# Weighing and summing routed expert rows on TensorE instead of VectorE and ScalarE, in the stage that combines a mixture of experts and normalises

## The chip, the cores and the metric

The kernel runs on one core of one Trainium2 chip. The metric is the device time of one execution in microseconds (us). The kernel before was run three times: 3461.42, 3462.2 and 3469.5 us, median 3462.2 us. All times of instructions come from one profiled execution, counted from the start of its span.

## The reference, cut to what matters

The program is two graph layers, each followed by a mixture of experts, with a residual added after each of the four. The part around the change, shortened:

```python
x = x + L0_gnn(layernorm(x), edges, ...)            # attention over 100,000 edges, 6250 nodes, width 256
# first mixture of experts: 8 experts, each row goes to its top 2, weights w by softmax
y = sum over the row's two experts e of  w[e] * (gelu(xn @ W1[e] + b1[e]) @ W2[e] + b2[e])
x = x + y                                           # <- the sum that the change rewrites
xn = layernorm(x)                                   # plain: (x - mean) / sqrt(var + eps)
e = edge_attr @ W_edge + b_edge                     # second graph layer
msg = relu(xn[src] + e)                             # gathers rows of xn (+ b_edge) by edge
```

## The kernel before, in words

Rows (nodes) are held in 49 tiles of 128 rows by 256 features; `mem.X` keeps all of x in SBUF, one row a partition. The experts' stage gathers each expert's rows, computes, and scatters every result row to `y_table` in DRAM, so that each node has its two expert rows side by side there (w = 0 and w = 1). The weights of the two rows are in `m.w12`, one scalar a partition, tile and w.

The change is within `phase_combine_norm`, which runs once, between the first mixture's experts and the edge messages. It works through nine blocks of 2, 5, 7, 7, 7, 7, 7, 4 and 3 tiles (`SIZES`), numbered 0 to 8 here. The order on each engine is the order of the code, and engines wait for one another through semaphores:

- SyncE loads a block's expert rows to one of three buffers `rows` (L2000) and stores the finished normalised tiles to `xn_table` (L2006). One queue holds both in order: the load of block n+3, then the store of block n.
- VectorE, for block n: X += w0 * row0, a tile at a time (L2039); X += the weighed row1, whole block (L2043, `combine`); `bn_stats` a tile (L2048) and seven small operations on [128, tiles] values up to the variance (L2050 to L2056); the bias addition of block n-1 (L2066, `add_bias`); then, once ScalarE has the root, the reciprocal and minus mean times reciprocal (L2060, L2061, `norms`).
- ScalarE: multiplies row1 by w1 in place (L2087, `weigh`), one block ahead; the root of the variance (L2092); and, after `norms`, x * rstd - mean * rstd, a tile at a time (L2096). Its program is weigh(0), then for each n: weigh(n+1), root(n), normalise(n).
- TensorE has no work in this stage. It ended the experts' products just before, and begins on the edge messages after it.

The edge messages' stage (`phase_edge_messages`) begins when this stage has stored everything: GpSimd then gathers rows of `xn_table` (L2202).

Of the kernel before, what the change touches and what calls it, by code (L numbers as in the profile page):

```python
# [4 lines left out]
fp32 = mybir.dt.float32  # L5
# [4 lines left out]
ALU = mybir.AluOpType  # L10
ACT = mybir.ActivationFunctionType
AX = mybir.AxisListType

P = 128
N = 6250
D = 256
# [36 lines left out]
RT = 7  # L53
# [20 lines left out]
def new_semaphore(nc, mem, ctx, name):  # L74
    s = ctx.enter_context(nc.semaphore(name))
    mem.used.setdefault(mem.stage, []).append(s)
    return s
# [7 lines left out]
def clear_earlier(eng, mem, last):  # L85

    for name in [n for n in mem.used if n <= last]:
        for s in mem.used.pop(name):
            eng.sem_clear(s)
# [1879 lines left out]
def phase_combine_norm(nc, mem, m, xn, bias_ap, table):  # L1969

    mem.stage += 1


    BUFS = 3
    SIZES = (2, 5, 7, 7, 7, 7, 7, 4, 3)
    BLOCKS = [(sum(SIZES[:n]), nt) for n, nt in enumerate(SIZES)]
    STEPS = len(BLOCKS)
    with ExitStack() as ctx:
        sb = lambda n, s: ctx.enter_context(nc.sbuf_tensor(f"cn_{n}", s, fp32))
        sem = lambda n: new_semaphore(nc, mem, ctx, f"cn_{n}")  # L1980
        rows = sb("rows", [P, BUFS, RT, 2, D])
        bias = sb("bias", [P, D])
        stats = sb("stats", [P, RT, 6])
        row_sum, row_diff, row_m2, var, std = (sb(n, [P, RT]) for n in ("row_sum", "row_diff", "row_m2", "var", "std"))
        minus = sb("minus", [P, NT])
        line, weighed, taken, var_ready, rooted = sem("line"), sem("weighed"), sem("taken"), sem("var_ready"), sem("rooted")
        normed, scaled, biased, bias_in, stored = sem("normed"), sem("scaled"), sem("biased"), sem("bias_in"), sem("stored")
        rows_in = [sem(f"rows_in{s}") for s in range(BUFS)]
        block = ctx.enter_context(nc.Block(no_gpsimd_drain=True))
        tiles_of = lambda n: slice(BLOCKS[n][0], sum(BLOCKS[n]))  # L1990
        row_of = lambda tensor, n: tensor[:, 0:BLOCKS[n][1]]

        @block.sync
        def _(sp):
            def load(n):
                if n >= BUFS:
                    sp.wait_ge(taken, n - BUFS + 1)
                t0, nt = BLOCKS[n]
                at = t0 * P * 2
                sp.dma_start(rows[:, n % BUFS, 0:nt, :, :].rearrange("p t w f -> p t (w f)"),  # L2000
                             mem.y_table[at:at + nt * P * 2, :].rearrange("(t p w) f -> p t (w f)", p=P, w=2)).then_inc(rows_in[n % BUFS], 16)

            def store(n):
                sp.wait_ge(biased, n + 1)
                t0, nt = BLOCKS[n]
                sp.dma_start(table[t0 * P:(t0 + nt) * P, :].rearrange("(t p) f -> p t f", p=P),  # L2006
                             xn[:, tiles_of(n), 0:D]).then_inc(stored, 16)

            load(0)
            sp.dma_start(bias[:, :], bias_ap.partition_broadcast(P)).then_inc(bias_in, 16)  # L2010
            for n in range(1, BUFS):
                load(n)
            for n in range(STEPS):
                if n + BUFS < STEPS:
                    load(n + BUFS)
                store(n)
            sp.wait_ge(stored, 16 * STEPS)

        @block.gpsimd
        def _(pool):  # L2020
            clear_earlier(pool, mem, mem.stage - 1)

        @block.vector
        def _(dve):
            v = nc.vector
            n_line = [0]

            def then(ins):

                ins.then_inc(line, 1)  # L2030
                n_line[0] += 1
                dve.wait_ge(line, n_line[0])

            def combine(n):
                s = n % BUFS
                dve.wait_ge(rows_in[s], 16 * (n // BUFS + 1))
                for j in range(BLOCKS[n][1]):
                    t = BLOCKS[n][0] + j
                    ins = v.scalar_tensor_tensor(mem.X[:, t, :], rows[:, s, j, 0, :], m.w12[:, t, 0:1], mem.X[:, t, :],  # L2039
                                                 op0=ALU.mult, op1=ALU.add)  # L2040
                then(ins)
                dve.wait_ge(weighed, n + 1)
                v.tensor_tensor(mem.X[:, tiles_of(n), :], mem.X[:, tiles_of(n), :], rows[:, s, 0:BLOCKS[n][1], 1, :], ALU.add).then_inc(taken, 1)  # L2043
                dve.wait_ge(taken, n + 1)

            def row_stats(n):
                for j in range(BLOCKS[n][1]):
                    ins = v.bn_stats(stats[:, j, :], mem.X[:, BLOCKS[n][0] + j, :])  # L2048
                then(ins)
                v.tensor_tensor(row_of(row_sum, n), stats[:, 0:BLOCKS[n][1], 1], stats[:, 0:BLOCKS[n][1], 4], ALU.add)  # L2050
                v.tensor_tensor(row_of(row_diff, n), stats[:, 0:BLOCKS[n][1], 1], stats[:, 0:BLOCKS[n][1], 4], ALU.subtract)
                then(v.tensor_tensor(row_of(row_m2, n), stats[:, 0:BLOCKS[n][1], 2], stats[:, 0:BLOCKS[n][1], 5], ALU.add))
                v.tensor_scalar(mem.mean[:, tiles_of(n)], row_of(row_sum, n), 0.5, None, ALU.mult)
                then(v.scalar_tensor_tensor(row_of(row_diff, n), row_of(row_diff, n), 0.25, row_of(row_diff, n), op0=ALU.mult, op1=ALU.mult))
                then(v.scalar_tensor_tensor(row_of(var, n), row_of(row_m2, n), 1.0 / D, row_of(row_diff, n), op0=ALU.mult, op1=ALU.add))
                v.tensor_scalar(row_of(var, n), row_of(var, n), EPS, None, ALU.add).then_inc(var_ready, 1)  # L2056

            def norms(n):
                dve.wait_ge(rooted, n + 1)
                then(v.reciprocal(mem.rstd[:, tiles_of(n)], row_of(std, n)))  # L2060
                v.scalar_tensor_tensor(minus[:, tiles_of(n)], mem.mean[:, tiles_of(n)], -1.0, mem.rstd[:, tiles_of(n)],  # L2061
                                       op0=ALU.mult, op1=ALU.mult).then_inc(normed, 1)

            def add_bias(n):
                dve.wait_ge(scaled, n + 1)
                v.tensor_tensor(xn[:, tiles_of(n), 0:D], xn[:, tiles_of(n), 0:D],  # L2066
                                bias[:, :].unsqueeze(1).to_broadcast([P, BLOCKS[n][1], D]), ALU.add).then_inc(biased, 1)

            for n in range(STEPS):
                combine(n)  # L2070
                row_stats(n)
                if n == 0:
                    dve.wait_ge(bias_in, 16)
                else:
                    add_bias(n - 1)
                norms(n)
            add_bias(STEPS - 1)
            dve.wait_ge(biased, STEPS)

        @block.scalar  # L2080
        def _(act):
            def weigh(n):
                s = n % BUFS
                act.wait_ge(rows_in[s], 16 * (n // BUFS + 1))
                for j in range(BLOCKS[n][1]):
                    t = BLOCKS[n][0] + j
                    ins = nc.scalar.activation(rows[:, s, j, 1, :], rows[:, s, j, 1, :], ACT.Copy, scale=m.w12[:, t, 1:2])  # L2087
                ins.then_inc(weighed, 1)

            def normalize(n):  # L2090
                act.wait_ge(var_ready, n + 1)
                nc.scalar.activation(row_of(std, n), row_of(var, n), ACT.Sqrt).then_inc(rooted, 1)  # L2092
                act.wait_ge(normed, n + 1)
                for j in range(BLOCKS[n][1]):
                    t = BLOCKS[n][0] + j
                    ins = nc.scalar.activation(xn[:, t, 0:D], mem.X[:, t, :], ACT.Identity,  # L2096
                                               bias=minus[:, t:t + 1], scale=mem.rstd[:, t:t + 1])
                ins.then_inc(scaled, 1)

            weigh(0)  # L2100
            for n in range(STEPS):
                if n + 1 < STEPS:
                    weigh(n + 1)
                normalize(n)


def sparse_moe(nc, mem, a, m, src, out=None):
# [495 lines left out]
```

## Time and profile before

| | |
|---|---|
| median of three runs | 3462.2 us |
| span of the profiled execution (its own time is the same to the digit shown) | 3462.2 us |
| TensorE matmul busy, weight loads busy | 72%, 58% |
| VectorE, ScalarE, GpSimd busy | 46%, 38%, 55% |
| the stage of the change: first rows landed to last bias addition | 1713.34 to 1797.55 us, 84.2 us |
| VectorE busy within it, in a block of seven tiles | 10.26 of 10.50 us |

Busy shares over the whole span say little here, since the stages have different limits. Of the 3462 us the stage of the change takes 84, and only its own rows tell what the change can move. A timeline row gives the start, the time from the first start to the last end of the merged instructions, the engine, the line, the tensors, and in brackets how long the engine was idle before and who ended that.

### The profile page before, as it was taken

To read this page: it belongs to the slowest core of one execution; us is meant where nothing else is said; L and a number is where in the kernel's file an instruction comes from. 1 tells how busy PE (TensorE), PEld (TensorE's weight loads), DVE (VectorE), ACT (ScalarE), POOL (GpSimd) and SP (SyncE) were. 2 spreads that over 40 slices of the span, in tenths; PEclk is the share of its full clock that TensorE was granted. 3 is DMA by queue.
4 is the path that set the end of the run, shared out by engine and by line. 5 is a ranking of instruction groups with operands and counts; after the bars stand their busy time and mean duration, and the time that the engine had idled before them with its cause. 6 is when DMAs were issued, how large, how long until landed. Compare 5 with 4: busy or idle time off the path is not lost. (4 is left out here: it accounts for less than half of the span.)

```text
span 3462.2 us, 51174 instructions
## 1 busy us (share of the span) xinstructions
PE 2496.0 (72%) x12468; PEld 1997.4 (58%) x12469; DVE 1593.5 (46%) x3496; ACT 1320.4 (38%) x2875; POOL 1896.4 (55%) x2005
## 2 busy tenths in 40 slices
PE   5366666766666537999618888888887878649993
PEld 4244444544444436888507777777676744437772
DVE  5366666666666850111284444444444454621115
ACT  5444444444444324344343323323333224624441
POOL 0577777777775372222117777777777710653331
PEclk9688787787888658999859999999999989769996
DMA  5455555555553352222365555555555410432236
GB/s 155 131 141 145 139 140 140 145 139 140 145 139 101 110 211 87 85 78 82 120 204 155 159 156 155 159 153 159 153 158 159 144 30 2 147 128 87 86 86 253
DMA packets 319925, 459.47 MB, mean 133 GB/s; under 512 B 56729, under 2 KB 213962, under 8 KB 319498
## 3 DMA queue, kind: packets, MB, share of 16 engines
q0 software_dynamic: 94560, 261.75, 25.3%
q1 hardware_dynamic: 212888, 180.18, 17.6%
q10 hardware_dynamic: 12276, 15.62, 1.3%
q14 instruction: 167, 1.37, 0.1%
q8 instruction: 34, 0.56, 0.1%
HBM read 376.96 MB, written 80.39 MB: 132 GB/s over the span
## 5 line engine op out<-in xcount | busy, mean ns | idle before, releaser
L603 POOL DMA_INDIRECT room<-h_table,src_idx x784 | 749.5, 956 | 351.4 <-issue 238.6
L2202 POOL DMA_INDIRECT em_msg<-xn_table,src_idx x784 | 749.0, 955 | 332.8 <-issue 238.5
L1113 PE MATMUL at_ps<-room,at_member 128*128 128x264 f32 x1568 | 491.6, 468 | 65.2 <-DVE room L969 59.7
L2278 PE MATMUL em_pse<-em_We,em_attr_t 128*128 128x256 f32 x1552 | 399.1, 416 | 157.6 <-DVE em_msg L2226 157.6
L2226 DVE TENSOR_TENSOR em_msg<-em_pse,em_msg 128x1024 f32<-128x1024 f32 x196 | 230.9, 1219 | 552.7 <-DMA em_msg<-xn_table,src_idx 552.7
L2331 ACT ACTIVATE em_msg<-em_msg 128x1024 f32<-128x1024 f32 x196 | 207.2, 1057 | 684.6 <-DVE em_msg L2226 677.4
L2278 PEld LDWEIGHTS em_pse<-em_We,em_attr_t 128*128 128x128 f32 x1552 | 314.3, 207 | 226.5 <-DVE em_msg L2226 172.5
L1113 PEld LDWEIGHTS at_ps<-room,at_member 128*128 128x128 f32 x1568 | 339.7, 228 | 145.7 <-DVE room L969 78.5
L2285 PE MATMUL em_psa<-em_msg,em_member 128*128 128x256 f32 x1584 | 361.0, 382 | 4.5 <-DVE acc L2236 4.5
L2285 PEld LDWEIGHTS em_psa<-em_msg,em_member 128*128 128x128 f32 x1584 | 303.8, 192 | 45.8 <-DVE acc L2236 4.9
L1823 POOL DMA_INDIRECT y_table<-room,m0e_dest x104 | 99.3, 955 | 298.2 <-DVE room L1844 282.7
L969 DVE TENSOR_TENSOR room<-room,at_psw 128x1024 f32<-128x1024 f32 x196 | 236.6, 1208 | 0.5 <-issue 0.5
L1185 ACT ACTIVATE at_apart<-iota_row,key_e 128x128 bf16<-128x128 f32 x784 | 233.6, 386 | 0.2 <-issue 0.2
L1823 POOL DMA_INDIRECT y_table<-room,m1e_dest x102 | 97.8, 959 | 224.4 <-DVE room L1844 207.6
L1081 PE MATMUL at_pst<-ident,at_score 128*128 128x128 f32 x49 | 22.9, 468 | 261.1 <-DVE at_score L896 261.1
L1867 PE MATMUL m0e_psh<-room,acc 128*128 128x256 f32 x832 | 190.1, 382 | 4.1 <-issue 4.1
L1877 PE MATMUL m0e_psy<-m0e_w,acc 128*128 128x256 f32 x832 | 188.2, 380 | 0.0
L1903 ACT ACTIVATE acc<-m0e_psh,m_b 128x256 f32<-128x256 f32 x208 | 98.5, 473 | 219.3 <-PE m0e_psh L1867 219.3
L2267 PE MATMUL em_pst<-ident,em_attr 128*128 128x128 f32 x784 | 103.2, 275 | 101.2 <-DMA em_attr<-in_edge_attr_dram 101.2
L1867 PEld LDWEIGHTS m0e_psh<-room,acc 128*128 128x128 f32 x832 | 154.5, 192 | 31.4 <-issue 4.5
L1903 ACT ACTIVATE acc<-m1e_psh,m_b 128x256 f32<-128x256 f32 x204 | 96.6, 473 | 180.1 <-PE m1e_psh L1867 180.1
L1877 PEld LDWEIGHTS m0e_psy<-m0e_w,acc 128*128 128x128 f32 x832 | 154.4, 191 | 18.5
(403 smaller groups left out, 3833.4 us busy)
## 6 DMA issues: line engine op xcount, KB each, us to landing
em_attr<-in_edge_attr_dram SPq DMA_DIRECT2D x97, 512.0 KB, 4.1
room<-x_sorted SPq DMA_DIRECT2D x105, 258.0 KB, 2.7
at_dst_row<-dst_flat SPq DMA_DIRECT2D x98, 256.0 KB, 4.0
room<-h_table,src_idx POOLq DMA_INDIRECT x784
at_resets<-reset_flat SPq DMA_DIRECT2D x784, 8.0 KB
em_msg<-xn_table,src_idx POOLq DMA_INDIRECT x784, 2.8
room<-in_x_dram SPq DMA_DIRECT2D x12, 896.0 KB, 10.5
cn_rows<-y_table SPq DMA_DIRECT2D x5, 1792.0 KB, 10.2
```

Of the source, the lines that this page charges most:

```text
L603: pool.indirect_dma_start(msg[:, s, j, :], None, mem.h_table[:, :], bass.IndirectOffsetOnAxis(ap=mem.src_idx[:, c:c + 1].bitcast(u32), axi ...
L969: nc.vector.tensor_tensor(part[:, :, 0:HD], part[:, :, 0:HD], of_part.unsqueeze(2).to_broadcast([P, HC * HEADS, HD]), ALU.mult).then_inc(m ...
L1113: ins = nc.tensor.matmul(sums[which], member[which][:, j, :], msg[:, s, c, :], start=(j == 0), stop=(j == CB - 1))
L1185: ins = nc.scalar.activation(apart[p][:, j, :], mem.iota_row[:, :], ACT.Abs, bias=col(mem.key_e, b * CB + j), scale=-1.0)
L1823: pool.indirect_dma_start(mem.y_table[:, :], bass.IndirectOffsetOnAxis(ap=dest[:, j:j + 1].bitcast(u32), axis=0), y[:, j, :], None).then_i ...
L1867: ins = nc.tensor.matmul(ps_h[:, (l * HB + b) % 2, 0:EN], W[l][:, e, k, b * P:(b + 1) * P], src_t[:, k, :], start=(k == 0), stop=(k == kb ...
L1877: ins = nc.tensor.matmul(ps_y[:, j % 2, 0:D], hT[hiddens - 1][:, k, j * P:(j + 1) * P], W[hiddens][:, e, k, :], start=(k == 0), stop=(k == ...
L2202: pool.indirect_dma_start(msg[:, s, j, :], None, mem.xn_table[:, :], bass.IndirectOffsetOnAxis(ap=mem.src_idx[:, c:c + 1].bitcast(u32), ax ...
L2226: nc.vector.tensor_tensor(msg[:, s, half, :], ps_e[h][:, :, :], msg[:, s, half, :], ALU.add)\
L2278: ins = nc.tensor.matmul(ps_e[h][:, j, :], attr_t[:, s % 2, c * P:(c + 1) * P], We[:, :], start=True, stop=True)
L2285: ins = nc.tensor.matmul(ps_a[:, bank, 0:D], marks[:, j, :], msg[:, s, j, :], start=(j == 0), stop=(j == CB - 1))
L2331: nc.scalar.activation(msg[:, s, half, :], msg[:, s, half, :], ACT.Relu).then_inc(relu_done, 1)
```

## The change

ScalarE no longer weighs expert rows. It makes diagonal matrices: for each tile and each of the two rows, `ident * w` (128 x 128) into `scales`, two blocks deep. TensorE, which was idle, multiplies: diagonal 0 times row0, plus diagonal 1 times row1, accumulated in PSUM, two matmuls a tile. VectorE's `combine` becomes one addition of a block's PSUM sums to X; its scalar-times-row additions are gone. The buffers `rows` come free when TensorE has read them (`summed`) instead of when VectorE has. ScalarE's order becomes: a root of a zero (which makes the table of the root load there), tiles of blocks 0 and 1, then for each n: root(n), normalise(n), tiles of block n+2. TensorE takes a block when its diagonals are ready, its rows have landed and VectorE has taken the sums two blocks earlier.

```diff
+        table_set = sb("table_set", [P, 1])
+        scales = sb("scales", [P, 2, RT, 2, P])
+        ps_s = [ctx.enter_context(nc.psum_tensor(f"cn_pss{s}", [P, RT + 1, D], fp32)) for s in range(2)]
...
             def load(n):
                 if n >= BUFS:
-                    sp.wait_ge(taken, n - BUFS + 1)
+                    sp.wait_ge(summed, n - BUFS + 1)
...
             def combine(n):
-                s = n % BUFS
-                dve.wait_ge(rows_in[s], 16 * (n // BUFS + 1))
-                for j in range(BLOCKS[n][1]):
-                    t = BLOCKS[n][0] + j
-                    ins = v.scalar_tensor_tensor(mem.X[:, t, :], rows[:, s, j, 0, :], m.w12[:, t, 0:1], mem.X[:, t, :],
-                                                 op0=ALU.mult, op1=ALU.add)
-                then(ins)
-                dve.wait_ge(weighed, n + 1)
-                v.tensor_tensor(mem.X[:, tiles_of(n), :], mem.X[:, tiles_of(n), :], rows[:, s, 0:BLOCKS[n][1], 1, :], ALU.add).then_inc(taken, 1)
+                dve.wait_ge(summed, n + 1)
+                v.tensor_tensor(mem.X[:, tiles_of(n), :], mem.X[:, tiles_of(n), :], ps_s[n % 2][:, 0:BLOCKS[n][1], :],
+                                ALU.add).then_inc(taken, 1)
                 dve.wait_ge(taken, n + 1)
...
+        @block.tensor
+        def _(pe):
+            for n in range(STEPS):
+                s = n % BUFS
+                pe.wait_ge(scales_ready, n + 1)
+                pe.wait_ge(rows_in[s], 16 * (n // BUFS + 1))
+                if n >= 2:
+                    pe.wait_ge(taken, n - 1)
+                for j in range(BLOCKS[n][1]):
+                    for w in range(2):
+                        ins = nc.tensor.matmul(ps_s[n % 2][:, j, :], scales[:, n % 2, j, w, :], rows[:, s, j, w, :],
+                                               start=(w == 0), stop=(w == 1))
+                ins.then_inc(summed, 1)
+
         @block.scalar
         def _(act):
-            def weigh(n):
-                s = n % BUFS
-                act.wait_ge(rows_in[s], 16 * (n // BUFS + 1))
+            def scale_tiles(n):
+                if n >= 2:
+                    act.wait_ge(summed, n - 1)
                 for j in range(BLOCKS[n][1]):
                     t = BLOCKS[n][0] + j
-                    ins = nc.scalar.activation(rows[:, s, j, 1, :], rows[:, s, j, 1, :], ACT.Copy, scale=m.w12[:, t, 1:2])
-                ins.then_inc(weighed, 1)
+                    for w in range(2):
+                        ins = nc.scalar.activation(scales[:, n % 2, j, w, :], mem.ident[:, :], ACT.Copy, scale=m.w12[:, t, w:w + 1])
+                ins.then_inc(scales_ready, 1)
...
-            weigh(0)
+            nc.scalar.activation(table_set[:, :], mem.zeros[:, 0:1], ACT.Sqrt)
+            scale_tiles(0)
+            scale_tiles(1)
             for n in range(STEPS):
-                if n + 1 < STEPS:
-                    weigh(n + 1)
                 normalize(n)
+                if n + 2 < STEPS:
+                    scale_tiles(n + 2)
```

ScalarE at the beginning of the stage, before: `cn_rows` are the expert rows, `cn_std` the roots, `acc` the normalised rows.

```order
L2087 ACTIVATE cn_rows<-cn_rows,m_w 128x256 x7
L2092 ACT_TABLE_LOAD
L2092 ACTIVATE cn_std<-cn_var 128x2
L2096 ACTIVATE acc<-room,cn_minus,rstd 128x256 x2
L2087 ACTIVATE cn_rows<-cn_rows,m_w 128x256 x7
L2092 ACTIVATE cn_std<-cn_var 128x5
L2096 ACTIVATE acc<-room,cn_minus,rstd 128x256 x5
```

The same place now (`cn_scales` are the diagonals; the line numbers are those of the changed kernel):

```order
L2113 ACT_TABLE_LOAD
L2113 ACTIVATE cn_table<-zeros 128x1
L2100 ACTIVATE cn_scales<-ident,m_w 128x128 x14
L2105 ACTIVATE cn_std<-cn_var 128x2
L2109 ACTIVATE acc<-room,cn_minus,rstd 128x256 x2
L2100 ACTIVATE cn_scales<-ident,m_w 128x128 x14
L2105 ACTIVATE cn_std<-cn_var 128x5
L2109 ACTIVATE acc<-room,cn_minus,rstd 128x256 x5
```

The table load and the diagonals of blocks 0 and 1 (4 + 10 instructions) stand ahead of the first root; the work between one normalisation and the next root is now 14 diagonals for a block that is two ahead, where it was seven weighings for a block one ahead.

VectorE from the norms of block 1 to the statistics of block 2, before (`room` is X):

```order
L2066 TENSOR_TENSOR acc<-acc,cn_bias 128x2x256
L2060 RECIPROCAL rstd<-cn_std 128x5
L2061 SCALAR_TENSOR_TENSOR cn_minus<-mean,rstd 128x5
L2039 SCALAR_TENSOR_TENSOR room<-cn_rows,m_w,room 128x256 x7
L2043 TENSOR_TENSOR room<-room,cn_rows 128x1792
```

And now (`cn_pss` is the PSUM tensor that TensorE fills):

```order
L2064 TENSOR_TENSOR acc<-acc,cn_bias 128x2x256
L2058 RECIPROCAL rstd<-cn_std 128x5
L2059 SCALAR_TENSOR_TENSOR cn_minus<-mean,rstd 128x5
L2040 TENSOR_TENSOR room<-room,cn_pss 128x1792
L2046 BN_STATS cn_stats<-room 128x6 x7
```

The seven scalar-times-row additions are gone; the block addition reads PSUM and waits for TensorE. On TensorE 98 matmuls of 128 x 256 (L2088) stand where there was nothing.

## Rows read from the trace of the kernel before

**Rows 1.** Busy us by engine, clock, DMA in three stretches; the first line names the columns.
```profile
core 0: us, PE busy (x) PEld busy (x) DVE busy (x) ACT busy (x) POOL busy (x), PEclk, DMA share, GB/s
1714.00:1722.00 8.00, 0.00 (x0) 0.00 (x0) 2.53 (x11) 3.83 (x8) 0.00 (x0) 0.50 1.02 393
...
1739.50:1750.00 10.50, 0.00 (x0) 0.00 (x0) 10.26 (x26) 6.55 (x15) 0.00 (x0) 0.50 0.76 237
...
2796.00:2802.00 6.00, 5.75 (x14) 4.60 (x15) 0.19 (x1) 0.00 (x0) 0.00 (x0) 0.50 0.00 0
```

**Rows 2.** Timeline of block 3, VectorE and ScalarE: start, us, engine, line, tensors.
```profile
1739.52 2.85 DVE L2039 SCALAR_TENSOR_TENSOR room<-cn_rows,m_w,room 128x256 f32<-128x256 f32 x7
1739.64 3.55 ACT L2096 ACTIVATE acc<-room,cn_minus,rstd 128x256 f32<-128x256 f32 x7 [1.50 <-DVE cn_minus L2061]
1742.41 2.02 DVE L2043 TENSOR_TENSOR room<-room,cn_rows 128x1792 f32<-128x1792 f32 x1
1749.74 0.19 DVE L2060 RECIPROCAL rstd<-cn_std 128x7 f32<-128x7 f32 x1
1750.05 2.85 DVE L2039 SCALAR_TENSOR_TENSOR room<-cn_rows,m_w,room 128x256 f32<-128x256 f32 x7
1750.17 3.55 ACT L2096 ACTIVATE acc<-room,cn_minus,rstd 128x256 f32<-128x256 f32 x7 [2.03 <-DVE cn_minus L2061]
```

**Rows 3.** Timeline of the stage's beginning, blocks 0 to 2.
```profile
1713.34 0.88 DVE L2039 SCALAR_TENSOR_TENSOR room<-cn_rows,m_w,room 128x256 f32<-128x256 f32 x2 [8.18 <-DMA cn_rows<-y_table]
...
1714.35 0.69 DVE L2043 TENSOR_TENSOR room<-room,cn_rows 128x512 f32<-128x512 f32 x1
...
1716.66 0.17 DVE L2056 TENSOR_SCALAR cn_var<-cn_var 128x2 f32<-128x2 f32 x1
1718.33 2.10 ACT L2087 ACTIVATE cn_rows<-cn_rows,m_w 128x256 f32<-128x256 f32 x5 [4.09 <-DMA cn_rows<-y_table]
1720.45 1.28 ACT L2092 ACT_TABLE_LOAD   x1
1721.75 0.20 ACT L2092 ACTIVATE cn_std<-cn_var 128x2 f32<-128x2 f32 x1
1722.05 0.17 DVE L2060 RECIPROCAL rstd<-cn_std 128x2 f32<-128x2 f32 x1 [5.22 <-ACT cn_std L2092]
...
1722.45 1.09 ACT L2096 ACTIVATE acc<-room,cn_minus,rstd 128x256 f32<-128x256 f32 x2 [0.50 <-DVE cn_minus L2061]
1723.45 2.89 ACT L2087 ACTIVATE cn_rows<-cn_rows,m_w 128x256 f32<-128x256 f32 x7
1724.43 1.49 DVE L2043 TENSOR_TENSOR room<-room,cn_rows 128x1280 f32<-128x1280 f32 x1
...
1729.64 2.56 ACT L2096 ACTIVATE acc<-room,cn_minus,rstd 128x256 f32<-128x256 f32 x5 [0.68 <-DVE cn_minus L2061]
...
1732.41 2.02 DVE L2043 TENSOR_TENSOR room<-room,cn_rows 128x1792 f32<-128x1792 f32 x1
```

**Rows 4.** Timeline of TensorE: bursts of 16 matmuls of 128x256 f32.
```profile
1809.39 3.62 PE L2294 MATMUL em_pse<-em_We,em_attr_t 128*128 128x256 f32 x16
...
1816.57 5.10 PE L2278 MATMUL em_pse<-em_We,em_attr_t 128*128 128x256 f32 x16 [2.68 <-DVE em_msg L2226]
...
2796.25 6.76 PE L2285 MATMUL em_psa<-em_msg,em_member 128*128 128x256 f32 x16 [4.45 <-DVE acc L2236]
```

**Rows 5.** Timeline of ScalarE in the attention stage: a 128x128 activation with one pointer operand.
```profile
902.20 4.76 ACT L1185 ACTIVATE at_apart<-iota_row,key_e 128x128 bf16<-128x128 f32 x16
```

**Rows 6.** The page's groups by line: VectorE adding a PSUM tensor to an SBUF tensor.
```profile
L969 DVE TENSOR_TENSOR room<-room,at_psw 128x1024 f32<-128x1024 f32 x196 | 236.6, 1208 | 0.5 <-issue 0.5
```

**Rows 7.** Timeline of the stage's end and the next stage's first gather.
```profile
1781.76 3.55 ACT L2096 ACTIVATE acc<-room,cn_minus,rstd 128x256 f32<-128x256 f32 x7 [2.03 <-DVE cn_minus L2061]
...
1790.45 0.96 DVE L2043 TENSOR_TENSOR room<-room,cn_rows 128x768 f32<-128x768 f32 x1
...
1794.98 1.58 ACT L2096 ACTIVATE acc<-room,cn_minus,rstd 128x256 f32<-128x256 f32 x3 [1.21 <-DVE cn_minus L2061]
...
1796.59 0.96 DVE L2066 TENSOR_TENSOR acc<-acc,cn_bias 128x768 f32<-128x768 f32 x1 [1.65 <-ACT acc L2096]
...
1801.16 0.99 POOL L2202 DMA_INDIRECT em_msg<-xn_table,src_idx  x1 [94.26 <-POOLq L1978]
```

More of the change, by code:

```diff
@@ L1985, in phase_combine_norm @@
         minus = sb("minus", [P, NT])
-        line, weighed, taken, var_ready, rooted = sem("line"), sem("weighed"), sem("taken"), sem("var_ready"), sem("rooted")
+        table_set = sb("table_set", [P, 1])
+        scales = sb("scales", [P, 2, RT, 2, P])
+        ps_s = [ctx.enter_context(nc.psum_tensor(f"cn_pss{s}", [P, RT + 1, D], fp32)) for s in range(2)]
+        line, scales_ready, summed = sem("line"), sem("scales_ready"), sem("summed")
+        taken, var_ready, rooted = sem("taken"), sem("var_ready"), sem("rooted")
         normed, scaled, biased, bias_in, stored = sem("normed"), sem("scaled"), sem("biased"), sem("bias_in"), sem("stored")
```

## The prediction

> **What bounds the kernel now.** The page's busy shares were read first and put aside: the change touches one stage of 84 us out of 3462, so its bound has to come from that stage. The table of stretches comes next. In a block of seven tiles VectorE is busy for 10.26 of 10.50 us, ScalarE for 6.55, TensorE not at all, its clock stands at 0.50 (1.2 GHz), and DMA has a share of 0.76 [rows 1]. So the steady part is VectorE's. The timeline of one block then shows the period: from one normalisation on ScalarE to the next, 1739.64 to 1750.17, is 10.53 us; VectorE's scalar-times-row additions (L2039) hold 2.89 of it, from 1739.52 to the block addition at 1742.41 [rows 2]. ScalarE waits 2.03 us for VectorE inside that period [rows 2]. The beginning differs. There VectorE waits 8.18 us for rows, and later 5.22 us for ScalarE, which weighed block 1 first (its rows came at 1718.33) and then loaded the root's table for 1.28 us before it could take the root of block 0 [rows 3].
>
> **What goes.** L2039 goes: 2.89 us in each seven-tile block. If VectorE stayed the bound, the change would be worth this everywhere; whether it stays is the question. The 5.22 us wait at the beginning goes too, since ScalarE's first root now waits for nothing but its variance.
>
> **What costs nothing.** The block addition reads PSUM instead of SBUF: 1024 elements of that form take 1.208 us [rows 6], by scale 2.11 for 1792, where 2.02 stands now [rows 2]; between -0.1 and +0.1, taken as 0. The table load and the diagonals of blocks 0 and 1 (14 instructions) need 1.28 + 4.2 us. The first four are wanted at 1713.34 and the other ten at 1718.33, behind VectorE's 8.18 us of idle time and ScalarE's own wait for rows [rows 3]; a stage begun late on ScalarE would uncover them, at most 1 us. Loads now wait for TensorE's sums, but they still sit on SyncE behind the store of an earlier block, and their rows are wanted two blocks, about 21 us, later; with a DMA share of 0.76 over 10.50 us a block needs 8 us of DMA, under the forecast's period of 10.5.
>
> **What is added, and its price.** A diagonal is a 128x128 activation with one pointer operand. Sixteen of such shape took 4.76 us, 0.2975 each [rows 5]; 14 take 4.17. The other end is the price of the 128x256 weighing, 2.89 us for seven, 0.413 each [rows 3]. I take the first, whose shape is the same. A burst of 16 matmuls of 128x256 took 3.62 us at full clock (0.226 each), 6.76 in a stretch that shows 0.50 throughout (0.423 each), and 5.10 after 2.68 us of idle time [rows 1, 4]. For a block's 14, taking two off at either price: 3.17, 5.91 and 4.65. TensorE stands at 0.50 when the stage begins, and would be idle for some 5 us between two bursts; the 6.76 stood behind 4.45 us of idle time, and the 5.10 shows that the clock can come back within a burst. I take 5.3, between 4.65 and 5.91.
>
> **The new wait.** ScalarE's order makes a loop over two blocks. The normalisation of block n is followed by the diagonals of block n+2; these release TensorE's burst n+2; that releases VectorE's addition n+2; and from there VectorE runs, with the statistics, the other block's bias addition, the root and the norms, to the normalisation of block n+2. Behind VectorE's waiting addition are queued the statistics and the bias addition of the block before, and the store waits for the latter. In numbers: seven normalisations at 0.49 us (3.55 for seven less 1.58 for three, over four [rows 7]) 3.45; diagonals 4.17; hand-over to TensorE and its first weight load 0.25; the burst 5.3; hand-over 0.05; from the block addition to the normalisation 7.76 (1742.41 to 1750.17 [rows 2]). Both hand-overs are estimates; rows 3 show 0.10 from the end of a root to the reciprocal that waits for it, so four of them on the path may be 0.6 too dear or 1 too cheap. Sum 20.98 us for two blocks, against 2 x 10.53 = 21.06. The loop breaks even at a burst of 5.4 us. So the 2.89 us leave VectorE and come back as its wait for TensorE; in the steady part nothing is won.
>
> **The sum, by the starts of the normalisations of blocks 0, 2, 4, 6, 8, which are one chain.**
> Block 0: rows at 1713.34, plus 0.25, plus four matmuls at the low clock 1.9 (four at 0.423 and 0.2 of drain, an estimate), 0.05, then 3.21 (addition to variance, 1714.35 to 1716.66, 2.31; 0.20 to the root; 0.70 from root to normalisation, 1721.75 to 1722.45): 1718.75 against 1722.45, 3.70 earlier [rows 3].
> Block 2: two normalisations 0.98, 4.17, 0.25, 5.3, 0.05, and 7.23 (1732.41 to 1739.64 [rows 2, 3]): 1736.73 against 1739.64, 2.91 earlier. VectorE must have done block 1 by then: rows at 1718.33, 0.25, ten matmuls 4.4, then 5.21 (1724.43 to 1729.64) gives 1728.2, in time for the addition at 1729.5 [rows 3].
> Blocks 4 and 6: 2 x 20.98, so 1778.69 against 1781.76, 3.07 earlier [rows 7].
> Block 8: 3.45, six diagonals 1.79, 0.25, six matmuls 2.7, 0.05, and 4.53 (1790.45 to 1794.98): 1791.46 against 1794.98, 3.5 earlier [rows 7]. The last bias addition, the store and the next stage's first gather (1801.16) follow at the same distances.
> The profiled execution took 3462.2 us, which is also the median of the runs: 3462.2 - 3.5 = **3458.7 us**. Nearly all of it is the wait for the root's table and the weighing ahead of it; moving the arithmetic itself gives nothing.
>
> **Rivals.**
> 1. Every burst runs wholly at 1.2 GHz, 5.91 us: three bursts of 14 on the chain, 0.61 each, 1.8 us less gain: 3460.5. For it: 6.76 for 16 behind 4.45 us of idle time [rows 4]; against it, the 5.10. The Trainium skill, TensorE: Matmul & The Clock Gate, section Loop structure matters more than you think, says that a loop which waits between bursts lets TensorE go cold and so runs its matmuls cold; by that rule this rival holds.
> 2. Bursts keep the full clock, 3.17 us: three times 2.13, and 2.0 in the small bursts of blocks 0 and 8: 8.4 more gain, 3450.3. Against it: the clock is at 0.50 all through the stage [rows 1], and fell in shorter gaps than these [rows 4].
> 3. VectorE stays the bound: 1.6 us at block 1 and 42 tiles of 0.41 us (2.85 for seven) after it, 18.7 in all, 3443.5. For it: 10.26 of 10.50 us busy [rows 1]. Against it: the loop above, which needs 18.9 us for two blocks even at the full clock, while VectorE alone would need 15.3; and 8 us of DMA a block, over its 7.6.
> 4. The other side, slower: ScalarE's diagonals cost as much as a weighing, 0.413 us. On the chain stand 3 x 14 + 6 = 48 of them, 0.116 more each, 5.5 us: 3462.2 - 3.5 + 5.5 = 3464.2. It decides from 0.37 us a diagonal. For it: same engine, same function, same pointer operand as L2087; against it: half the columns, and rows 5.
>
> **How the numbers follow.** Forecast 0.60, rival 1 0.16, rival 2 0.09, rival 3 0.03, rival 4 0.08, something unseen 0.04. About what a measurement of this kernel can tell from no change is 0.3%, 10.4 us; the three runs before lie 8 us apart. Forecast, rivals 1 and 4 lie within it, rivals 2 and 3 beyond it on the fast side: faster 0.12, within 0.84, slower 0.04, which is left to what is unseen, as it would need 1.5 us more in each of nine blocks. The range reaches down to rival 2 and up to rivals 4 and 1 together (3466): 3450 to 3467.
>
> **What would show it.** Right: ScalarE's root of block 0 follows its variance within 0.3 us, and the first normalisation stands near 1718.8; 14 diagonals take 4.2 us; bursts of 14 take 4.7 to 5.9, with the clock between 0.5 and 1; VectorE waits 1 to 5 us for TensorE ahead of each seven-tile addition; the period stays near 10.5. Wrong: bursts of 3.2, a period near 9.4 or even 7.6, diagonals of 0.4, a block addition clearly over 2.1 us, or loads that VectorE or TensorE wait for after block 2.

## The result, and the profile after

Eight runs of the changed kernel have a median of 3474.59 us, against 3464.17 us for the kernel before in eight runs: a ratio of 1.003, 95% interval 1.002 to 1.004. Forecast were 3458.7 us and a range of 3450 to 3467. The profiled execution's span is 3470.7 us, against 3462.2. The stage, from its first load's issue to the end of its last bias addition, took 94.1 us (1709.07 to 1803.22) instead of 88.7. (The 84.2 us given further up for the kernel before are counted from the landing of the first rows instead.)

The stretches of blocks 3 and 4 on ScalarE, after; columns as in [rows 1]:

```profile
core 0: us, PE busy (x) PEld busy (x) DVE busy (x) ACT busy (x) POOL busy (x), PEclk, DMA share, GB/s
1739.30:1751.90 12.60, 9.80 (x34) 7.86 (x33) 7.52 (x18) 7.76 (x22) 0.00 (x0) 0.80 0.63 198
1751.90:1762.70 10.80, 6.12 (x21) 4.79 (x21) 7.52 (x18) 7.84 (x22) 0.00 (x0) 0.78 0.79 255
```

VectorE's busy time fell from 10.26 to 7.52 us a block, as it should; the blocks took 12.7 and 10.8 us instead of 10.5. No engine is full. The waits of the stage, after (who <- for whom: us in total, times, longest):

```profile
DVE room L2040 <- PE cn_pss L2088: 38.4, 9, 11.9
PEld cn_pss L2088 <- ACT cn_scales L2100: 25.8, 7, 5.1
PE cn_pss L2088 <- ACT cn_scales L2100: 23.0, 7, 4.7
ACT cn_std L2105 <- DVE cn_var L2054: 22.4, 8, 5.0
```

VectorE waits for TensorE, TensorE for ScalarE, ScalarE for VectorE: the three stand in one line. Its beginning, as a timeline, which answers to [rows 3]:

```profile
1709.08 1.28 ACT L2113 ACT_TABLE_LOAD   x1 [6.52 <-PEq L1760]
1710.37 0.20 ACT L2113 ACTIVATE cn_table<-zeros 128x1 f32<-128x1 f32 x1
1710.48 4.18 ACT L2100 ACTIVATE cn_scales<-ident,m_w 128x128 f32<-128x128 f32 x14
...
1717.19 0.69 DVE L2040 TENSOR_TENSOR room<-room,cn_pss 128x512 f32<-128x512 f32 x1 [11.86 <-PE cn_pss L2088]
...
1720.02 0.17 DVE L2058 RECIPROCAL rstd<-cn_std 128x2 f32<-128x2 f32 x1 [0.34 <-ACT cn_std L2105]
...
1720.41 1.09 ACT L2109 ACTIVATE acc<-room,cn_minus,rstd 128x256 f32<-128x256 f32 x2 [0.50 <-DVE cn_minus L2059]
```

And TensorE's bursts in this stage, after:

```profile
1713.40 3.75 PE L2088 MATMUL cn_pss<-cn_rows,cn_scales 128*128 128x256 f32 x8 [8.53 <-DMA cn_rows<-y_table]
1718.25 4.55 PE L2088 MATMUL cn_pss<-cn_rows,cn_scales 128*128 128x256 f32 x20 [1.09 <-DMA cn_rows<-y_table]
1725.64 6.31 PE L2088 MATMUL cn_pss<-cn_rows,cn_scales 128*128 128x256 f32 x28 [2.84 <-ACT cn_scales L2100]
1734.76 9.34 PE L2088 MATMUL cn_pss<-cn_rows,cn_scales 128*128 128x256 f32 x28 [2.81 <-ACT cn_scales L2100]
1746.91 8.00 PE L2088 MATMUL cn_pss<-cn_rows,cn_scales 128*128 128x256 f32 x28 [2.80 <-ACT cn_scales L2100]
1759.59 8.88 PE L2088 MATMUL cn_pss<-cn_rows,cn_scales 128*128 128x256 f32 x28 [4.68 <-ACT cn_scales L2100]
1770.39 8.00 PE L2088 MATMUL cn_pss<-cn_rows,cn_scales 128*128 128x256 f32 x28 [1.92 <-ACT cn_scales L2100]
...
1791.54 4.54 PE L2088 MATMUL cn_pss<-cn_rows,cn_scales 128*128 128x256 f32 x12 [4.10 <-ACT cn_scales L2100]
```

Here is the miss, in the counts. A block of seven tiles has 14 matmuls in the program, and 28 in the trace; two tiles have 4, and 8 in the trace. A 128x256 matmul of f32 operands is two records on TensorE here. The rows of [rows 4], read in the prediction as bursts of 16 matmuls, were bursts of 8. The profile's page of the kernel before could have told it:

```profile
L2278 PE MATMUL em_pse<-em_We,em_attr_t 128*128 128x256 f32 x1552 | 399.1, 416 | 157.6 <-DVE em_msg L2226 157.6
...
L2267 PE MATMUL em_pst<-ident,em_attr 128*128 128x128 f32 x784 | 103.2, 275 | 101.2 <-DMA em_attr<-in_edge_attr_dram 101.2
```

L2278 is reached for 97 batches of 8 chunks (98 batches of 1024 edges, the first is at L2294): 776 calls, 1552 records. The transposes of the same chunks are 784 records for 784 calls.

The end of the stage, which answers to [rows 7]:

```profile
1786.19 3.55 ACT L2109 ACTIVATE acc<-room,cn_minus,rstd 128x256 f32<-128x256 f32 x7 [2.03 <-DVE cn_minus L2059]
...
1800.64 1.58 ACT L2109 ACTIVATE acc<-room,cn_minus,rstd 128x256 f32<-128x256 f32 x3 [1.21 <-DVE cn_minus L2059]
...
1802.26 0.96 DVE L2064 TENSOR_TENSOR acc<-acc,cn_bias 128x768 f32<-128x768 f32 x1 [1.65 <-ACT acc L2109]
...
1806.83 1.00 POOL L2217 DMA_INDIRECT em_msg<-xn_table,src_idx  x1 [99.73 <-POOLq L1978]
```

Theory A, tested below: a block's diagonals, its burst of 28 records and VectorE's work stand in a loop of 15.7 us plus the burst over two blocks, and the burst has twice the records that were priced. One lap of the loop, from the normalisation of block 2 to that of block 4, with the burst at 1746.91 above:

```profile
1739.22 3.55 ACT L2109 ACTIVATE acc<-room,cn_minus,rstd 128x256 f32<-128x256 f32 x7 [1.50 <-DVE cn_minus L2059]
1742.67 4.18 ACT L2100 ACTIVATE cn_scales<-ident,m_w 128x128 f32<-128x128 f32 x14
1754.94 2.02 DVE L2040 TENSOR_TENSOR room<-room,cn_pss 128x1792 f32<-128x1792 f32 x1 [3.08 <-PE cn_pss L2088]
1762.70 3.55 ACT L2109 ACTIVATE acc<-room,cn_minus,rstd 128x256 f32<-128x256 f32 x7 [2.03 <-DVE cn_minus L2059]
```

The lap takes 23.48 us, of which the burst is 8.00. The other 15.48 are the forecast's 15.7 with a shorter hand-over to TensorE.

### The profile page after: what moved, and what is told of

The parts are those of the page before. It is cut to its first block and busy times, and to the rows that moved or that the text cites. A ratio compares the mean times of both kernels' runs of the same rounds, so it can differ in the third digit from the quotient of the medians.

```text
span 3470.7 us, 51568 instructions
## 1 busy us (share of the span) xinstructions
PE 2553.2 (74%) x12664; PEld 2037.0 (59%) x12665; DVE 1574.5 (45%) x3447; ACT 1330.1 (38%) x2925; POOL 1898.5 (55%) x2005
## 5 line engine op out<-in xcount | busy, mean ns | idle before, releaser
L1081 PEld LDWEIGHTS at_pst<-ident,at_score 128*128 128x128 f32 x49 | 8.7, 178 | 262.4 <-DVE at_score L896 262.4
```

## The experiments

"Stage" is always first load issued to end of the last bias addition, in the one profiled execution of each kernel.

**Half of TensorE's work.** The second row is left out of the sum.

```diff
-                    for w in range(2):
-                        ins = nc.tensor.matmul(ps_s[n % 2][:, j, :], scales[:, n % 2, j, w, :], rows[:, s, j, w, :],
-                                               start=(w == 0), stop=(w == 1))
+                    ins = nc.tensor.matmul(ps_s[n % 2][:, j, :], scales[:, n % 2, j, 0, :], rows[:, s, j, 0, :],
+                                           start=True, stop=True)
```

> The changed kernel with one matmul a tile instead of two (the second row of each node is left out of the sum); ScalarE still makes both diagonals. Stage length means from the first load's issue to the end of the last bias addition: 88.7 us before, 94.2 in the changed kernel. Theory A (each f32 matmul is two records on TensorE, so a block's 14 matmuls are 28 records, and the loop over two blocks is 15.7 us plus a burst of 6.3 to 12): a burst of 14 records, 3.2 to 6.2 us, stage 83.6 to 86.4, near 84.8, so about 9 us less than the changed kernel. Rival B (the loop is held by ScalarE's order and its waits, TensorE's length is covered): stage stays within 1.5 us of 94.2. Rival C (the time is lost outside of the stage): the stage shortens but the total stays over 3470.

Stage 84.3 us, ratio to the kernel before 1.0009 (1.0000 to 1.0018). TensorE's bursts in it:

```profile
1730.07 5.08 PE L2087 MATMUL cn_pss<-cn_rows,cn_scales 128*128 128x256 f32 x14 [0.53 <-ACT cn_scales L2099]
1741.49 6.19 PE L2087 MATMUL cn_pss<-cn_rows,cn_scales 128*128 128x256 f32 x14 [6.33 <-ACT cn_scales L2099]
1750.11 4.97 PE L2087 MATMUL cn_pss<-cn_rows,cn_scales 128*128 128x256 f32 x14 [2.43 <-ACT cn_scales L2099]
```

Theory A holds: with seven calls, 14 records, the bursts of seven tiles are 4.9 to 6.2 us, near the 4.65 to 5.91 that the prediction had priced for 14 calls, and the stage is 4.4 us shorter than before, where 3.5 had been forecast. Rival B falls. The total moved less (8 us below the changed kernel's first median, which is under rival C's 3470, and 2.6 above the kernel before). This kernel's x differs from here on, so its second mixture may route other rows, and only its stage is read.

**Half of ScalarE's diagonals.** One diagonal a tile serves both matmuls, so the second row is weighed by the first row's weight.

```diff
-                        ins = nc.tensor.matmul(ps_s[n % 2][:, j, :], scales[:, n % 2, j, w, :], rows[:, s, j, w, :],
+                        ins = nc.tensor.matmul(ps_s[n % 2][:, j, :], scales[:, n % 2, j, 0, :], rows[:, s, j, w, :],
                                                start=(w == 0), stop=(w == 1))
...
-                    for w in range(2):
-                        ins = nc.scalar.activation(scales[:, n % 2, j, w, :], mem.ident[:, :], ACT.Copy, scale=m.w12[:, t, w:w + 1])
+                    ins = nc.scalar.activation(scales[:, n % 2, j, 0, :], mem.ident[:, :], ACT.Copy, scale=m.w12[:, t, 0:1])
```

> The changed kernel with one diagonal a tile, used for both matmuls (the second row gets the first row's weight). Stage length 94.2 us in the changed kernel. Theory A: the loop loses 2.05 us of ScalarE's 4.17 and keeps its bursts of 28 records: about 1 us less in each of five blocks and half of that in the small ones, stage 84.5 to 90.5, near 87.5. Rival B (the loop is held by ScalarE): about 2 us less in each block, stage near 83. Rival D (only TensorE counts, ScalarE is covered): stage within 1.5 us of 94.2.

Stage 84.2 us, ratio to the kernel before 1.0008 (0.9999 to 1.0018): the stage is 10 us below the changed kernel's, more than theory A's 7 and a little outside its bounds. Rival D falls. Rival B's 83 is nearer than theory A's 87.5, and it is the half matmuls above that exclude B. Four of the five bursts of 28 records show why A was exceeded:

```profile
1732.91 6.31 PE L2088 MATMUL cn_pss<-cn_rows,cn_scales 128*128 128x256 f32 x28 [0.54 <-ACT cn_scales L2099]
1742.29 8.00 PE L2088 MATMUL cn_pss<-cn_rows,cn_scales 128*128 128x256 f32 x28 [3.07 <-ACT cn_scales L2099]
1752.13 6.31 PE L2088 MATMUL cn_pss<-cn_rows,cn_scales 128*128 128x256 f32 x28 [1.84 <-ACT cn_scales L2099]
...
1771.88 6.31 PE L2088 MATMUL cn_pss<-cn_rows,cn_scales 128*128 128x256 f32 x28 [0.28 <-ACT cn_scales L2099]
```

Three are at the full clock's 6.31, behind idle times of 0.3 to 1.8 us; the fifth took 7.87. So TensorE's own part became shorter too: the five take 34.8 us, against 40.5 in the changed kernel.

The lap from the normalisation of block 2 (1746.49) to that of block 4 (1766.23) fits theory A's loop. It is 19.74 us: the 15.48 of the changed kernel, less 2.04 for seven diagonals (4.18 against 2.14 us), plus the burst of 6.31, are 19.75.

**Three sets of diagonals**, so that TensorE has its weights a block earlier. Nothing is left out of the result; the diff is shortened to its main lines.

```diff
-        scales = sb("scales", [P, 2, RT, 2, P])
+        scales = sb("scales", [P, 3, RT, 2, P])
...
-                if n + 2 < STEPS:
-                    scale_tiles(n + 2)
+                if n + 3 < STEPS:
+                    scale_tiles(n + 3)
```

> The changed kernel with three sets of diagonals instead of two: ScalarE makes the diagonals of block n+3 after the normalisation of block n, so that TensorE has its weights a block early. Same work, nothing left out. Theory A (what costs is that diagonals, burst and VectorE's work stand in one line over two blocks): the line is broken, the period falls from 11.9 to about 9 us a block, VectorE's waits for TensorE fall from 38 us to some 20, stage 74 to 78, total 16 to 20 us below the changed kernel and 8 to 12 below the kernel before. Rival E (TensorE's bursts alone are too long for any order): period stays over 11, stage over 90. Rival C (lost outside of the stage): total over 3465 even with a short stage.

Stage 76.3 us, ratio 0.9979 (0.9970 to 0.9988), median 3456.2 against 3463.82: by its interval it is faster than the kernel before, by 7.6 us. VectorE's block additions in it:

```profile
1738.89 2.01 DVE L2040 TENSOR_TENSOR room<-room,cn_pss 128x1792 f32<-128x1792 f32 x1
...
1747.10 2.01 DVE L2040 TENSOR_TENSOR room<-room,cn_pss 128x1792 f32<-128x1792 f32 x1
...
1755.31 2.01 DVE L2040 TENSOR_TENSOR room<-room,cn_pss 128x1792 f32<-128x1792 f32 x1
...
1767.00 2.02 DVE L2040 TENSOR_TENSOR room<-room,cn_pss 128x1792 f32<-128x1792 f32 x1 [3.97 <-PE cn_pss L2088]
```

The period is 8.21 us where the line is broken, with the same records on every engine, and VectorE's waits for TensorE fell from 38.4 to 19.8 us; rivals C and E fall. One wait is left behind the stage's beginning, at block 6. The stage became 12.4 us shorter than that of the kernel before, the total 7.6. Run again, beside the next version:

> Three sets of diagonals once more, beside the version with earlier loads: stage 75 to 78, total 7 to 9 us below the kernel before if the 4 us that its first total lacked (stage 12.4 us shorter, median 7.6) stay, 12 below if they were chance.

Stage 74.3, median 3456.95 against 3468.34, ratio 0.9969 (0.9958 to 0.9980): 11.4 us. The stage is 14.3 us shorter this time, so the total lacks some 3 us of the stage's gain, after 4.7 in the first run. That this is chance is not shown; where it may lie is looked at further down.

**Three sets, and loads one store earlier on SyncE.**

```diff
-            for n in range(1, BUFS):
+            for n in range(1, BUFS + 1):
                 load(n)
             for n in range(STEPS):
-                if n + BUFS < STEPS:
-                    load(n + BUFS)
+                if n + BUFS + 1 < STEPS:
+                    load(n + BUFS + 1)
                 store(n)
```

> Three sets of diagonals, and each load of expert rows issued one store earlier on SyncE (load of block n+4, then store of block n). With three sets alone, TensorE sat idle 3.3 us ahead of block 5 and 2.8 us ahead of block 6 with its diagonals long made, and VectorE waited 3.97 us at block 6. Theory: the rows came late, since their load stood behind the store of an earlier block; that wait of 3.97 us goes, the period is 8.2 us throughout, stage 72 to 73.5 against 76.3, total 3 to 4 us below three sets alone. Rival (TensorE waited for PSUM, that is for VectorE): stage 75.5 to 77.

Stage 71.8 us, median 3453.3 against 3468.34 (five runs), ratio 0.9965 (0.9951 to 0.9978). This is the lowest median of all versions, but its interval overlaps that of three sets alone (0.9958 to 0.9980), so the 3.65 us between their medians are not shown to be the loads'. The block addition at the place of the wait:

```profile
1750.07 0.20 DVE L2058 RECIPROCAL rstd<-cn_std 128x7 f32<-128x7 f32 x1 [0.48 <-ACT cn_std L2105]
...
1750.39 2.01 DVE L2040 TENSOR_TENSOR room<-room,cn_pss 128x1792 f32<-128x1792 f32 x1
...
1758.01 2.01 DVE L2040 TENSOR_TENSOR room<-room,cn_pss 128x1792 f32<-128x1792 f32 x1
```

VectorE no longer waits for TensorE there: the rows had come late, behind a store, and the rival falls. The period is 8.21 us (1742.18 to 1750.39) where ScalarE makes 14 diagonals between two roots, and VectorE then waits 0.48 us for the root; it is 7.62, VectorE alone, in the block where ScalarE makes only eight.

**The kernel before with the root ahead.** The part of the forecast gain that has nothing to do with TensorE.

```diff
+            nc.scalar.activation(table_set[:, :], mem.zeros[:, 0:1], ACT.Sqrt)
             weigh(0)
-            for n in range(STEPS):
+            normalize(0)
+            weigh(1)
+            for n in range(1, STEPS):
```

> The kernel before with the root's table loaded at the stage's beginning and the first root and normalisation put ahead of the weighing of block 1; VectorE still does the sums. Theory: the 5.22 us wait of VectorE for the first root goes, block 1's rows and their weighing are next (weighing ends near 1720.7 instead of VectorE's block addition at 1724.43), so 3.7 us less in the stage: 85.0 against 88.7, total 3460.5 against 3464.2 median. Rival: the wait is hidden anyway by the landing of later rows, stage within 1 us of 88.7.

Stage 85.2 us, median 3459.78 against 3463.82, ratio 0.9991 (0.9982 to 1.0000). In its beginning VectorE waits 0.34 us for the first root, where it had waited 5.22 [rows 3]:

```profile
1717.50 0.17 DVE L2061 RECIPROCAL rstd<-cn_std 128x2 f32<-128x2 f32 x1 [0.34 <-ACT cn_std L2093]
...
1721.09 1.49 DVE L2044 TENSOR_TENSOR room<-room,cn_rows 128x1280 f32<-128x1280 f32 x1 [0.56 <-ACT cn_rows L2088]
```

The 3.5 us of the stage are the forecast's whole gain, and the table load and the order at the beginning bring it without TensorE. The total's interval reaches up to no change, so a gain in the total is not shown.

**The clock.** Two versions give TensorE records to fill its gaps, eight or five extra matmuls (identity with the bias row) after each burst. With five the diff has `range(5)`.

```diff
                 ins.then_inc(summed, 1)
+                if 1 <= n < STEPS - 1:
+                    pe.wait_ge(taken, n)
+                    if n == 1:
+                        pe.wait_ge(bias_in, 16)
+                    for _k in range(8):
+                        nc.tensor.matmul(ps_s[(n + 1) % 2][:, RT, :], mem.ident[:, :], bias[:, :], start=True, stop=True)
```

> The changed kernel with eight more matmuls (identity with the bias row, into the unused eighth tile of the other PSUM buffer) after each burst, so that TensorE has work in its gaps. Theory A, its clock part: bursts of 28 records at 6.3 us, where they are 6.3 to 9.3 now; period (15.7 + 6.3)/2 = 11.0 instead of 11.9; stage 87 to 91 instead of 94.2, total 3 to 7 us below the changed kernel. Rival (the extra records hold up the next burst by as much as the clock gives): stage 93 to 96.

> The changed kernel with five more matmuls (ten records) after each burst instead of eight, 2.2 us at full clock, where the gaps were 2.8 to 4.8 us, so that they end before the next burst's diagonals are made. Clock part of theory A: most bursts of 28 at 6.3 us and none held up, period about 11.0, stage 87 to 91 against 94.1 and 95.6. Rival (the clock falls in the rest of the gap all the same, or the clock is not what the stage waits for): stage 93 to 96, bursts of 8 us and more.

Stages 94.8 and 95.0 us, ratios 1.0018 (1.0009 to 1.0027) and 1.0042 (1.0029 to 1.0056): nothing gained. With five:

```profile
1738.59 2.32 PE L2096 MATMUL cn_pss<-cn_bias,ident 128*128 128x256 f32 x10
1744.58 8.00 PE L2088 MATMUL cn_pss<-cn_rows,cn_scales 128*128 128x256 f32 x28 [3.66 <-ACT cn_scales L2106]
1752.41 2.32 PE L2096 MATMUL cn_pss<-cn_bias,ident 128*128 128x256 f32 x10
1754.57 6.21 PE L2088 MATMUL cn_pss<-cn_rows,cn_scales 128*128 128x256 f32 x28
```

Where a gap of 3.66 us was left, the burst took 8.00 as it did without; where none was left, it took 6.21 and began right behind the extra records, which may have held it up. The chain that the forecast follows, that of the even blocks, was not helped: its bursts of blocks 2, 4 and 6 took 6.31, 8.00 and 8.57 us with five and 6.21, 8.00 and 8.00 with eight, against 6.31, 8.00 to 8.78 and 8.00 to 8.59 in the three profiles of the changed kernel. So these runs don't test what a full clock on that chain would give. What the clock adds to these bursts does go into the stage: in the two repeats below they are 1.4 us longer in sum than in the first profile, and so are the stages (95.6 and 95.5 against 94.1). At the full clock's 6.31 the two would be 3.4 us shorter than in the first profile (twice 1.69), an estimate that no run here tests.

**What lies outside of the stage.** The medians lay 10.4 us apart, the stages 5.5. Three kernels ask whether the rest is the change's: the changed kernel again, twice; the kernel before with 98 matmuls on TensorE that nobody waits for; and the kernel before with a longer stage.

> The changed kernel once more. Its stage was 5.5 us longer than before in the first profiles (94.2 against 88.7) while the medians lay 10.4 apart. Theory A with bursts of 28 records and a clock that moves between its levels gives a stage of 93 to 98 us by where the changes of the clock fall; median then 3469 to 3472 if nothing else grows, 3474 to 3476 if some 5 us outside of the stage are the change's too.

> The changed kernel a third time, for the spread of its stage (94.1 and 95.6 so far) and of its distance to the kernel before (10.4 and 8.7 us): stage 93 to 98, distance 6 to 11 us.

Stages 95.6 and 95.5; medians 3477.04 against 3468.33, ratio 1.0025 (1.0016 to 1.0034), and 3476.99 against 3468.34, 1.0023 (1.0012 to 1.0034).

```diff
+        @block.tensor
+        def _(pe):
+            pe.wait_ge(bias_in, 16)
+            for n in range(STEPS):
+                if n >= 1:
+                    pe.wait_ge(taken, n)
+                for j in range(2 * BLOCKS[n][1]):
+                    nc.tensor.matmul(ps_d[:, 0, :], mem.ident[:, :], bias[:, :], start=True, stop=True)
```

> The kernel before, with TensorE given the same 98 matmuls in this stage, of the identity with the bias row, into a PSUM tensor that nobody reads and nobody waits for. Stage as before, 88.7 within 0.5 us. If the extra 5 us outside of the stage come with TensorE's longer program or its activity there: total 4 to 6 us over the kernel before (3468 to 3470). If they come with the stage's length or with chance: within 1.5 us of the kernel before.

Stage 88.5, ratio 0.9993 (0.9984 to 1.0002): TensorE's program and activity cost nothing where nobody waits for them.

```diff
+            for j in range(22):
+                v.bn_stats(pad[:, j, :], mem.X[:, j, :])
             add_bias(STEPS - 1)
```

> The kernel before with 22 more statistics operations on VectorE ahead of the last bias addition, written to a tensor that nobody reads: stage longer by 22 x 0.33 less the 1.65 us that VectorE waits there anyway, about 5.6 us (94.3). If the rest of the kernel only shifts: total 3469 to 3470. If the rest grows when the stage is later: 3473 to 3475.

Stage 94.1, median 3473.72 against 3468.33, ratio 1.0015 (1.0006 to 1.0024): 5.4 us in the stage, 5.4 in the total. The rest only shifts. So of the 8.7 to 10.4 us between the changed kernel and the kernel before, 5.5 to 6.9 stand in the stage. The other 2 to 5 are not explained.

Part of them may be chance: in the two repeats the stage's 6.9 and 6.8 us lie within the total's interval. But the profiles speak against chance alone. From the next stage's first gather to the end of the span, the four profiles of kernels that sum on VectorE (the kernel before and its three variants) show 1657.6 to 1661.0 us, and all ten of kernels that sum on TensorE 1661.1 to 1665.8; the nearest two are 0.1 us apart, the means 4.1. So a part that belongs to the change seems to stand behind the stage, and it has the size of what both runs of three sets lacked. TensorE's extra program does not bring it (1657.6 with the 98 matmuls that nobody waits for), nor does a longer stage (1658.5). Its cause is not shown.

## Why the prediction was wrong

The step that failed is the price of a burst. It took the x16 of [rows 4] for 16 matmuls, where they are 8 calls of two records, and so gave a block's 14 matmuls 4.65 to 5.91 us. They took 6.31 to 9.34, on the chain of the even blocks 6.31, 8.00 and 8.00. The form of the loop and its break-even, at 5.4 us, stood; with the true burst the same sum comes out on the other side. The Trainium skill, FP8 and Floating Point Precision, section TensorE Precision Notes, says that true FP32 goes through the array in four passes; 4 x 256 columns at 2.4 GHz would be 427 ns a matmul, an estimate from that page. The trace agrees: a call is two records, 0.216 us apart at the full clock, 0.43 us together, and 14 calls took 6.31 us.

Term by term, on the chain of the even blocks:

| step | forecast | measured |
|---|---|---|
| first root behind its variance, table load and diagonals covered | within 0.3 us, covered | VectorE waits 0.34 for the root; load at 1709.08, covered |
| 14 diagonals | 4.17 | 4.18 |
| hand-over to TensorE | 0.25 | 0.06 (diagonals of block 4 end at 1746.85, burst at 1746.91) |
| burst of two tiles | 1.9 | 3.75 |
| **burst of seven tiles** | **5.3** | **6.31, 8.00, 8.00 (blocks 2, 4, 6)** |
| burst of three tiles | 2.7 | 4.54 |
| block addition out of PSUM, seven tiles | 2.0 | 2.02 |
| block addition to normalisation | 7.76 | 7.76 (1754.94 to 1762.70) |

Block 0 was normalised at 1720.41, 2.0 us earlier than before instead of 3.7; block 6 at 1786.19 against 1781.76, 4.4 later instead of 3.1 earlier; block 8 at 1800.64 against 1794.98, 5.7 later instead of 3.5 earlier. The gain at the beginning was real, and the laps behind it gave it back and more. The one term accounts for the miss in the stage: the five bursts of the chain took 10.1 us more than was priced (1.85, 1.01, 2.70, 2.70 and 1.84), the shorter hand-overs gave back about 0.9, and the last normalisation stands 9.2 us behind its forecast (1800.64 against 1791.46). The total missed its forecast by 15.9 us; of the other 6.7, 2.0 lie between the two medians of the kernel before (3462.2 and 3464.17), and the rest is the unexplained part, where the forecast let everything behind the stage follow unchanged.

The rivals: none was this one. Rival 4, the slower one, looked for the price in ScalarE's diagonals, and that price was right at 0.30 us. Rival 3 had VectorE as the bound in view; three sets of diagonals with earlier loads come near it, with a period of 8.21, and reach its 7.6 only in a block with fewer diagonals. Rival 1's rule, that bursts between waits run cold (the Trainium skill, TensorE: Matmul & The Clock Gate, section Loop structure matters more than you think), half agrees: 28 records wholly at 1.2 GHz would be 11.8 us by 0.423 each, an estimate, and the longest burst took 9.34, so the clock rose within bursts, as forecast. Of the 14-record bursts above one did run wholly low, 6.19 us behind 6.33 of idle time.

In the stage the sign came from one mis-sized term. The range was left by it too: the stage's 5.5 us more, added to either median of the kernel before, are over 3467, without the unexplained part. A chance of 0.04 for slower was too low because every case stood on the same count.

## What to carry to other kernels

Before a row's price is used, divide its count by the calls that the program makes; one call may be several records, here two for each f32 matmul. Work moved off the bounding engine gives only what the loop through the other engines leaves. Write the loop down, with its break-even, and if it doesn't pay, look first for one more buffer that breaks it: here the same work in three buffers instead of two turned +0.3% into -0.2 to -0.3%. Then look at the queue: a load that stands behind a store can be the next wait.

## What the runs showed that was not expected

In this trace a 128x256 f32 matmul is two records, 0.216 us apart at the full clock and 0.427 at the low one, while a 128x128 f32 transpose is one. Bursts of the same 28 records took 6.31, 8.00, 8.88 and 9.34 us in one stage, by how many of their records ran at the low clock: none in the first, some 8, 11 and 14 in the others. In the burst of 8.00 us of block 4 the first records are 0.216 us apart and the slow ones follow, so the clock fell after the burst had begun, and rose again. The stage's beginning moved by up to 15 us from one profiled execution to another (1706.4 to 1721.7 us over all kernels here), with the same code ahead of it.
